# A cross-attention layer on eight cores: one program in a new order on all four engines

## What was changed

The set of loads and of matmuls stays the same. The order of the calls changes on all four engines, and so do the bank tables. Three score products of the first group come between the keys of that group, keys, values, scores and attention of the later groups are mixed more finely, and two of the four `project_ctx` go to the last part of the program. On TensorE `transpose_ctx(0)` now comes ahead of `prep_m(0)`, `project_ctx(0)` between the two `prep_m`, and `transpose_x(0)` behind two `keys`. Of the copies out of PSUM, 19 of keys are on ScalarE (17 before), 21 of values (20 before) and 11 of probabilities (7 before). Subtractions of the maximum on VectorE are those of tiles 0, 2, 3, 4, 6 and 7 (before 3, 4 and 7), and normalisations of probabilities there are those of tiles 0, 4, 5 and 7 (before 3 and 5); GpSimd has the others. Several additions of epsilon, normalisations of x, context and hidden tiles, and the small steps of the last part also change their engine. The helpers themselves are as before.

```diff
-X_AT = [(6, 0), (6, 1), (0, 3), (1, 3)]
-CTX_AT = [(2, 0), (7, 1), (7, 5), (7, 8)]
-XF_AT = [(5, 0), (5, 1), (3, 5), (6, 9)]
-M_AT = [((0, 0), (1, 0)), ((3, 0), (4, 0))]
-W_AT = [((3, 2), (5, 2)), ((4, 2), (2, 2))]
...
+X_AT = [(1, 1), (3, 1), (5, 9), (4, 9)]
+CTX_AT = [(0, 0), (5, 1), (3, 4), (2, 8)]
+XF_AT = [(3, 0), (5, 8), (7, 20), (1, 25)]
+M_AT = [((1, 0), (2, 0)), ((4, 0), (5, 0))]
+W_AT = [((0, 2), (7, 1)), ((4, 2), (6, 1))]
...
-KEYS_ON_ACT = [0, 1, 2, 3, 5, 7, 6, 8, 9, 13, 17, 18, 19, 20, 23, 24, 25]
-KEYS_ON_DVE = [4, 10, 11, 12, 14, 15, 16, 21, 22, 26, 27, 29, 30, 31, 28]
-VALUES_ON_ACT = [0, 1, 2, 3, 4, 6, 7, 8, 9, 13, 14, 18, 19, 21, 22, 23, 24, 26, 27, 29]
-VALUES_ON_DVE = [5, 10, 11, 12, 15, 16, 17, 20, 25, 28, 30, 31]
-PROBS_ON_ACT = [7, 4, 5, 8, 10, 12, 13]
-PROBS_ON_DVE = [2, 0, 1, 3, 6, 11, 9, 14, 15]
-ATTENDED = [1, 0, 3, 2, 4, 5, 6, 7]
+KEYS_ON_ACT = [1, 2, 0, 3, 5, 6, 8, 7, 13, 15, 14, 19, 17, 16, 21, 24, 30, 28, 31]
+KEYS_ON_DVE = [4, 10, 11, 9, 12, 22, 18, 23, 20, 29, 27, 26, 25]
+VALUES_ON_ACT = [0, 13, 3, 1, 11, 6, 9, 4, 2, 10, 12, 14, 24, 23, 26, 16, 17, 20, 30, 27, 31]
+VALUES_ON_DVE = [15, 7, 5, 8, 19, 18, 22, 21, 28, 25, 29]
+PROBS_ON_ACT = [2, 3, 0, 1, 4, 6, 8, 11, 9, 10, 14]
+PROBS_ON_DVE = [5, 7, 12, 13, 15]
+ATTENDED = [0, 1, 2, 3, 4, 5, 6, 7]
...
-            warm_up(); prep_m(0, None, None); transpose_ctx(0, None); prep_m(1, None, None); project_ctx(0, None)
-            transpose_x(0, None); keep_warm(3, KEYS_AT[0], None); keys(0, 0, None); keys(0, 1, m_out(0, 1))
-            keys(0, 2, m_out(0, 0)); keys(0, 3, m_out(1, 1)); keys(0, 4, ctx_out(0)); transpose_ctx(1, k_out(0))
-            keys(0, 5, m_out(1, 0)); keys(0, 6, k_out(1)); project_ctx(1, xf_out(0)); transpose_x(1, x_out(0))
-            keys(0, 7, k_out(2)); prep_v(1, k_out(3), k_out(4)); prep_v(0, k_out(5), xf_out(1))
-            keys(1, 0, ctx_out(1)); transpose_x(2, k_out(7)); keys(1, 1, x_out(1)); transpose_x(3, k_out(6))
-            keys(1, 2, k_out(8)); keys(1, 3, x_out(2)); keys(1, 4, k_out(9)); transpose_width(x_out(3))
-            keys(1, 5, k_out(10)); keys(1, 6, k_out(11)); keys(1, 7, k_out(12)); transpose_ctx(2, k_out(13))
-            scores(2, 0, width_out()); scores(0, 0, k_out(14)); scores(1, 0, k_out(15)); scores(1, 1, w_out(0, 1))
...
-            transpose_f(2, cross_probs_out(0)); ffn_down_part(4, (0, 1), h_out(4)); transpose_f(3, h4_out(1))
-            cross_up(0, gelu_out(7)); cross_scores(2, gelu_out(8)); cross_scores(3, down_out(3))
-            ffn_down_part(4, (2, 3)); cross_down(0, cross_out(1)); transpose_c(1, f_out(2)); transpose_f(4, f_out(3))
-            keep_warm(3, SELF_AT[1], gelu_out(9)); self_scores(1, gelu_out(9)); cross_scores(4, h4_out(0))
...
+            warm_up(); transpose_ctx(0, None); prep_m(0, None, None); project_ctx(0, None); prep_m(1, None, None)
+            keep_warm(3, KEYS_AT[0], None); keys(0, 0, None); keys(0, 3, None); transpose_x(0, m_out(0, 0))
+            keys(0, 1, m_out(0, 1)); keys(0, 2, m_out(1, 0)); keys(0, 4, ctx_out(0)); transpose_ctx(1, m_out(1, 1))
+            keys(0, 5, k_out(1)); prep_v(1, k_out(2), k_out(0)); prep_v(0, k_out(4), k_out(3))
+            transpose_x(1, xf_out(0)); keys(0, 6, x_out(0)); keys(1, 0, k_out(5)); scores(0, 0, ctx_out(1))
+            keys(1, 2, k_out(6)); transpose_width(x_out(1)); keys(0, 7, k_out(8)); keys(1, 3, s_out(0))
+            scores(1, 0, k_out(10)); keys(1, 1, width_out()); keys(1, 5, k_out(7)); keys(1, 7, k_out(11))
+            scores(1, 1, s_out(2)); keys(1, 4, k_out(13)); transpose_ctx(2, k_out(9)); keys(1, 6, w_out(0, 1))
+            scores(0, 1, k_out(15)); scores(2, 0, w_out(1, 1)); values(0, s_out(3)); values(1, w_out(0, 0))
+            values(4, k_out(14)); values(8, w_out(1, 0)); values(3, s_out(1)); values(13, v_out(0))
+            values(5, k_out(12)); values(15, ctx_out(2)); values(11, s_out(4)); values(9, v_out(13))
+            values(6, v_out(3)); values(7, v_out(1)); values(10, v_out(11)); values(2, v_out(15))
+            project_ctx(1, v_out(6)); transpose_probs(1, 0, v_out(9)); keys(2, 0, v_out(4)); keys(2, 3, v_out(7))
+            transpose_ctx(3, v_out(5)); keys(2, 6, v_out(2)); transpose_x(2, xf_out(1)); keys(2, 1, v_out(8))
...
+            transpose_f(4, h4_out(0)); cross_scores(3, down_out(3)); cross_scores(2, gelu_out(9))
+            project_ctx(3, down_out(4)); project_ctx(2, f_out(3)); cross_scores(4, f_out(2))
+            transpose_c(1, cross_out(1)); keep_warm(3, SELF_AT[1], f_out(4)); self_scores(1, f_out(4))
+            transpose_cross(2, cross_exps_out(3)); transpose_cross(3, cross_out(0)); cross_up(2, cross_exps_out(2))
+            transpose_cross(4, cross_exps_out(4)); transpose_self(1, c_out(1)); cross_up(3, xf_out(2))
+            transpose_c(0, xf_out(3)); keep_warm(2, CD_AT[2], cross_probs_out(2)); cross_down(2, cross_probs_out(2))
+            cross_up(4, self_exps_out(1)); self_attend(1, cross_probs_out(3)); cross_down(3, h4_out(2))
...
-            exp_table(); scale_bias(); m_high_half(0, 1); context_in(0); m_high_half(0, 0); keys_in(0)
-            m_high_half(1, 1); values_in(0); m_high_half(1, 0); keys_out(0, 0); keys_out(0, 1); keys_out(0, 2)
-            keys_out(0, 3); x_epsilon(add_epsilon, 2); context_in(1); keys_in(1); keys_out(0, 5); values_in(1)
-            keys_out(0, 7); queries_out(1); keys_out(0, 6); ctx_epsilon(add_epsilon, 3); keys_out(1, 0)
-            queries_out(2); keys_out(1, 1); queries_out(3); keys_out(1, 5); v_high_half(0, 1); v_high_half(1, 1)
...
+            ctx_epsilon(add_epsilon, 0); context_in(0); scale_bias(); keys_in(0); x_epsilon(add_epsilon, 0)
+            m_high_half(0, 0); m_high_half(0, 1); m_high_half(1, 0); m_high_half(1, 1); values_in(0)
+            ctx_epsilon(add_epsilon, 1); exp_table(); keys_out(0, 1); keys_out(0, 2); keys_out(0, 0); keys_out(0, 3)
+            xf_copy(0); keys_in(1); keys_out(0, 5); context_in(1); values_in(1); ctx_epsilon(add_epsilon, 2)
+            keys_out(0, 6); queries_out(1); keys_out(1, 0); keys_out(0, 7); v_high_half(1, 1); v_high_half(0, 1)
+            keys_out(1, 5); v_high_half(1, 0); ctx_epsilon(add_epsilon, 3); v_high_half(0, 0); keys_out(1, 7)
...
-            ctx_statistics(0); x_statistics(0); ctx_aggregate(0); x_aggregate(0); ctx_epsilon(add_epsilon, 0)
-            x_epsilon(add_epsilon, 0); normalise_ctx(dve, 0); bound_values(); m_low_half(0, 1); ctx_statistics(1)
-            m_low_half(0, 0); ctx_aggregate(1); kn_low_half(0); ctx_epsilon(add_epsilon, 1); m_low_half(1, 1)
-            x_statistics(1); vn_low_half(0); x_aggregate(1); m_low_half(1, 0); x_epsilon(add_epsilon, 1); xf_copy(0)
...
+            ctx_statistics(0); ctx_aggregate(0); x_statistics(0); x_aggregate(0); normalise_ctx(dve, 0)
+            bound_values(); kn_low_half(0); m_low_half(0, 0); m_low_half(0, 1); ctx_statistics(1); x_statistics(1)
+            m_low_half(1, 0); ctx_aggregate(1); m_low_half(1, 1); x_aggregate(1); normalise_ctx(dve, 1)
+            ctx_statistics(2); x_epsilon(add_epsilon, 1); ctx_aggregate(2); keys_out(0, 4); vn_low_half(0)
+            queries_out(0); x_statistics(2); max_weights(1, 0); kn_low_half(1); max_weights(1, 1); max_weights(0, 1)
+            max_weights(0, 0); widen_width(); bias_scores(0, 0); keys_out(1, 2); scale_weights(); keys_out(1, 3)
+            ctx_statistics(3); bias_scores(1, 0); normalise_ctx(dve, 2); x_aggregate(2); ctx_aggregate(3)
...
-            set_tail_constants(); ctx_deviation(0); x_deviation(0); scale_small_queries(); normalise_x(pool, 0)
-            set_centred(); ctx_deviation(1); normalise_ctx(pool, 1); x_deviation(1); x_deviation(2); residual(pool, 0)
-            normalise_x(pool, 2); x_deviation(3); ctx_deviation(2); normalise_x(pool, 3); ctx_deviation(3)
-            residual(pool, 3); residual(pool, 1); residual(pool, 2); scale_rows(); shift_scores(pool, 1)
-            shift_scores(pool, 0); shift_scores(pool, 2); normalise_probs(pool, 1); normalise_probs(pool, 0)
-            normalise_probs(pool, 2); ffn_bias(pool, 0); h_deviation(0); normalise_h(pool, 0)
-            normalise_probs(pool, 4); h_deviation(1); normalise_h(pool, 1); shift_scores(pool, 5)
-            shift_scores(pool, 6); normalise_probs(pool, 6); ffn_bias(pool, 2); h_deviation(2)
-            normalise_probs(pool, 7); f_deviation(1); f_deviation(0); f_gain(pool, 1); f_shift(pool, 0)
...
+            ctx_deviation(0); scale_small_queries(); x_deviation(0); normalise_x(pool, 0); ctx_deviation(1)
+            x_deviation(1); normalise_x(pool, 1); residual(pool, 1); scale_rows(); ctx_deviation(2)
+            set_tail_constants(); ctx_deviation(3); shift_scores(pool, 1); x_deviation(2); normalise_x(pool, 2)
+            normalise_probs(pool, 1); residual(pool, 0); set_centred(); normalise_probs(pool, 2); x_deviation(3)
+            normalise_x(pool, 3); residual(pool, 2); normalise_probs(pool, 3); shift_scores(pool, 5); h_deviation(0)
```

(133 more changed lines are left out.)

100 lines of the change are left out of this document (7 added, 93 removed).

## What the kernel has to compute

```python
qn, kn, vn = ln(x), ln(ctx), ln(ctx)                      # each with its own gain and shift
q, k, v = (einsum('btd,hed->bhte', z, W) for z, W in ((qn, Wq), (kn, Wk), (vn, Wv)))
p = softmax((q @ k.T + rel_bias[t - s]) / 8)
x1 = x + concat_heads(p @ v) @ fc_w.T + fc_b
y = x1 + gelu(ln(x1) @ W1.T + b1) @ W2.T + b2             # hidden width 512
# second layer: the queries come from y, the keys and values from the context
nX, nF = ln(ctx), ln(y)
a = softmax(nF @ nX.T / sqrt(128)) @ nX
c = gelu(a @ fc1.T + fc1_b) @ fc2.T + fc2_b               # 4 hidden units
nc = ln(c)
s = softmax(nc @ nc.T / sqrt(128)) @ nc
out = nF + gamma2 * (c + gamma1 * s)
```

## Baseline

| | |
|---|---|
| time, median of 3 runs | 145.02 us (144.79 to 145.21) |
| profiled execution, span of its slowest core (core 4) | 143.3 us |
| spans of the eight cores | 138.2, 143.2, 141.9, 143.2, 143.3, 138.3, 138.4, 139.6 us |
| TensorE matmuls busy, core 4 | 133.5 us (93%) |
| VectorE busy, core 4 | 116.7 us (81%) |
| ScalarE busy, core 4 | 87.1 us (61%) |
| GpSimd busy, core 4 | 66.3 us (46%) |
| chain that ended last, core 4 | TensorE 78%, VectorE 6%, issue 6%, DMA 5%, ScalarE 2% |

### Profiler output for the unedited kernel

How to read it: one execution, slowest core, us unless ns; L and a number is a source line. 1 busy time by engine, 2 the same in 40 slices (tenths; PEclk the granted TensorE clock), 3 DMA queues, 4 the chain that set the end, 5 groups by cost and what they waited for, 6 DMA issues and landing times.

```text
span 143.3 us, 4151 instructions; the slowest of 8 cores (138.2 to 143.3 us)
## 1 busy us (share of the span) xinstructions
PE 133.5 (93%) x1217; PEld 107.5 (75%) x1217; DVE 116.7 (81%) x312; ACT 87.1 (61%) x185; POOL 66.3 (46%) x87
## 2 busy tenths in 40 slices
PE   5499999999999999999999999999999999988890
PEld 5479999974566898675699835869998898767570
DVE  5658746999999989899689499989978677989872
ACT  3067378539479795027381106895548988997950
POOL 2975349940096095023304158350474722665930
PEclk9965599999999999999999999999999999999999
DMA  4899700000000000000000000000000000001003
GB/s 85 231 298 321 253 2 2 2 0 5 0 0 2 5 0 5 0 0 5 0 2 0 7 0 0 0 5 0 5 0 2 5 0 2 0 7 37 0 5 110
DMA packets 2966, 5.02 MB, mean 35 GB/s; under 512 B 381, under 2 KB 1410, under 8 KB 2946
## 3 DMA queue, kind: packets, MB, share of 16 engines
q1 hardware_dynamic: 2946, 4.77, 11.5%
HBM read 4.24 MB, written 0.52 MB: 33 GB/s over the span
## 4 chain that ended last, share of the span: by engine, by line
PE 78%; DVE 6%; issue 6%; DMA 5%; ACT 2%; SPq 1%; DVEq 1%; ACTq 0%
PE bank L663 14%; PE bank L696 10%; PE bank L676 10%; PE bank L646 6%; PE bank L647 6%; PE bank L648 6%; PE bank L686 5%; DMA hid<-in_heads_kq 5%; PE bank L717 4%; PE bank L726 4%; PE bank L583 1%; PE bank L597 1%; PE bank L633 1%; PE bank L573 1%; PE bank L813 1%
## 5 line engine op out<-in xcount | busy, mean ns | idle before, releaser
L646 PE MATMUL bank<-kn_hi,m_lo 128*128 128x256 f32 x64 | 20.1, 314 | 0.2 <-DVE kbuf L1213 0.2
L979 ACT ACTIVATE vbuf<-bank 128x512 f32<-128x512 f32 x20 | 11.9, 597 | 12.5 <-PE bank L663 12.0
L425 POOL TENSOR_TENSOR prob<-prob,b_rcp 128x1024 f32<-128x1024 f32 x6 | 11.3, 1904 | 17.7 <-DVE b_rcp L1248 17.7
L647 PE MATMUL bank<-kn_lo,m_hi 128*128 128x256 f32 x64 | 19.0, 296 | 0.0
L648 PE MATMUL bank<-kn_hi,m_hi 128*128 128x256 f32 x64 | 18.9, 295 | 0.0
L696 PEld LDWEIGHTS bank<-vbuf,probT 128*64 128x64 f32 x256 | 14.1, 137 | 1.7 <-issue 1.7
L971 ACT ACTIVATE kbuf<-bank 128x512 f32<-128x512 f32 x17 | 10.1, 601 | 8.6 <-PE bank L648 8.3
L696 PE MATMUL bank<-vbuf,probT 128*64 128x128 f32 x256 | 15.0, 274 | 0.2 <-DVE probT L1227 0.2
L676 PE MATMUL bank<-kbuf,qn 128*64 128x512 f32 x64 | 14.9, 596 | 0.0
L420 POOL TENSOR_TENSOR prob<-prob,b_mx 128x1024 f32<-128x1024 f32 x5 | 9.5, 1911 | 9.8 <-DVE b_mx L1240 9.8
L646 PEld LDWEIGHTS bank<-kn_hi,m_lo 128*128 128x128 f32 x64 | 13.2, 206 | 0.9 <-issue 0.8
(11 more groups left out here) (181 smaller groups left out, 334.9 us busy)
## 6 DMA issues: line engine op xcount, KB each, us to landing
xcs<-in_xc SPq DMA_DIRECT2D x4, 256.0 KB, 8.8
hid<-in_heads_kq SPq DMA_DIRECT2D x2, 512.0 KB, 6.2
hid<-in_heads_vf SPq DMA_DIRECT2D x1, 1024.0 KB, 10.3
...
```

The source lines that it names most:

```text
L425: engine.tensor_tensor(prob[:, t % PROBS], prob[:, t % PROBS], b_rcp[:, t, :].unsqueeze(2).to_broadcast((P, H, SEQ)), ALU.mult).then_inc(s ...
L646: mm(dst, m_lo[:, hp, par, :], kn_hi[:, g, :], start=True, stop=False)
L647: mm(dst, m_hi[:, hp, par, :], kn_lo[:, g, :], start=False, stop=False)
L979: activation(vbuf[:, s % VRING, n * HP // 2:(n + 1) * HP // 2, :], by_head(from_), ACT.Copy).then_inc(v_evac_act, 1)
```

## On the chip

The edit cost 4.3% of the run time.

The changed kernel takes 150.63 us (median of 4 runs, 150.51 to 151.98) against 145.12 us for the kernel before (median of 4): ratio 1.0426, 95% interval 1.0343 to 1.051. It is slower by 5.5 us; the range ended at 146.0 us. Some executions are longer because the cores of one die are granted a lower clock, by far the longest one of 169.18 us among the experiments, and all ratios leave such executions out.

The account below looks back on a forecast made before the run. The prediction took TensorE to bound the kernel over nearly its whole length. From 145.0 us it took 1.2 us (start) and 0.4 us (end) and added 0.5 us (new waits), giving 143.9 us, range 140.3 to 146.0 us.

Parts of the forecast that it names:

- A new order can at best keep this stretch and at worst open waits in it.: Core 1, 18 to 118 us: TensorE busy 99.48 of 100 us, matmuls unchanged, so only new waits could lose time.
- I charge 0.5 us for new waits.: Finer mixture of keys, scores, values and attention: less slack between a product and the copy freeing its bank; 0.5 us lost.
- the 1.22 us that the prediction used: Subtractions and normalisations: 1.90 us each on GpSimd, claimed to take 1.22 us each on VectorE.
- the five more operations on VectorE, about 6 us, are roughly paid back by seven copies given to ScalarE: Engine balance: five more subtractions and normalisations add about 6 us to VectorE, roughly offset by seven copies moved to ScalarE.
- 1.2 us gained at the start.: Way to core 1's first keys: 0.53 us of transposes and 0.94 us of projection taken off, 1.2 us counted.
- The larger chance that was left open: Start, slow cores: if the shorter wait also keeps TensorE fast, up to 5 us gained; possible, not counted on.
- Two projections moved into the idle time of the tail, 0.4 us gained.: End: TensorE busy 19.66 of 25.3 us, about 5.6 us idle; two projections move into it, some 0.4 us gained.
- The way to a slower kernel.: Mixed middle: TensorE waits on VectorE's queue of biases, maxima and copies by 2.5 us or more, 146.2 us; slower 0.26.

## Looking back

### Why the prediction was wrong

**The main cause: more changes between two forms of matmul.** From the first keys to the last attend, the middle, which is over two thirds of the span, the new order changes the form 37 times instead of 13: between matmuls on 128\*128 of the array (keys, transposes, feed-forward) and matmuls on 128\*64 halves (scores, values, attend), with two of each count into and out of products on 64\*128. It does so because it mixes these steps finely. With the kernel before changed in nothing but the places of seven steps of TensorE, so that it changes form 27 times, the time rose from 145.26 to 147.57 us (ratio 1.0188, 1.0127 to 1.0249), 0.165 us for each of the 14 changes. With 17 more changes from one kind of step to another, but always within one form, it stayed at 145.35 us (1.0011, 0.998 to 1.0041). On core 0, at the upper clock, this stretch of the changed kernel is 4.1 us longer than before (96.82 and 100.95 us). Work worth 0.6 us left it (two projections out, a pair of transposes in), so 4.7 us came in. The steps next to changes of form, each set against its own kind among neighbours of one form, account for 3.4 us more than before (5.3 us instead of 1.9 us), 0.14 us for each of the 24 changes; the other 1.3 us are waits (told below). The runs thus show a price of 0.14 to 0.17 us. That the changed kernel gets this part back with fewer changes was not shown: when fourteen of its steps were moved so that like steps stand together, the changes fell only to 33, new waits came, and it took 152.98 us.

The Trainium skill says that a change costs, in "TensorEngine Tiling (Array Packing)", section Key Properties: "Changing tiling mode (not just tile) drains the TensorE". The runs agree that each change has a price, the one above, and also with its "not just tile": scores, values and attend alternate between the two halves, and mixing them among themselves left the time at 145.35 us. Whether the drain is the whole of the price is not shown.

**"A new order can at best keep this stretch and at worst open waits in it."** This is the step that failed. The prediction took a stretch with TensorE busy 99.48 of 100 us as full, with idle time as the only way to lose, and so put the price of the order itself at nothing. The loss stands inside the busy time: after the change 98.78 us are booked as busy, with 901 matmuls in them instead of 939. The end of a matmul is modelled, so a matmul held up by a change of form overlaps the modelled end of its neighbour, and nothing names it as a wait. Nor does the change keep the set of matmuls in this stretch, as the prediction said: the two projections leave it.

**"I charge 0.5 us for new waits."** Right in kind, too small. The waits in the middle cost about 1.3 us by starts. The two largest take 0.4 and 0.5 us; the first can be followed to its source on core 0:

```profile
38.51 1.90 POOL L425 TENSOR_TENSOR prob<-prob,b_rcp 128x1024 f32<-128x1024 f32 x1 [1.71 <-DVE b_rcp L1249]
38.82 2.67 DVE L420 TENSOR_TENSOR prob<-prob,b_mx 128x1024 f32<-128x1024 f32 x1
40.37 1.72 POOL L466 TENSOR_TENSOR xcs<-xcs,rows 128x256 f32<-128x256 f32 x1
41.42 1.87 DVE L1222 COPY vbuf<-bank 128x512 f32<-128x512 f32 x3
42.24 0.36 PE L646 MATMUL bank<-kn_hi,m_lo 128*128 128x256 f32 x1 [0.22 <-DVE vbuf L1222]
```

The subtraction moved to VectorE takes 2.67 us here, not the 1.22 us that the prediction used, while GpSimd runs two operations of its own; the copies of the values come behind it, and a key product waits for its bank. Its predecessor started at 41.74 us, so it comes 0.50 us later, where neighbours follow after 0.12 us. Later in the same trace it is GpSimd that is slow, beside a normalisation on VectorE that keeps its 1.22 us:

```profile
72.96 1.22 DVE L425 TENSOR_TENSOR prob<-prob,b_rcp 128x1024 f32<-128x1024 f32 x1
73.19 2.75 POOL L420 TENSOR_TENSOR prob<-prob,b_mx 128x1024 f32<-128x1024 f32 x1 [7.58 <-DVE b_mx L1241]
```

In both places the operation that starts second is the long one. That the other engine holds it up is read from these overlaps; no run tested it. The step that the five more operations on VectorE, about 6 us, are roughly paid back by seven copies given to ScalarE did not hold either: VectorE is busy 120.9 us on core 4, not 116.7 us. What that costs shows only in the waits.

**1.2 us gained at the start.** Right on core 1: the context transposes fill the wait for the weights, and the first keys start 1.12 us earlier. Core 0 gains 0.62 us, and core 4, the slowest core in both profiles, nothing (14.06 instead of 13.92 us); why is open. The larger chance that was left open, that the slow cores keep their clock and win 5 us, did not come: on core 1 sixteen weight products still take 2.08 us, on core 0 1.16 us.

**Two projections moved into the idle time of the tail, 0.4 us gained.** Wrong in sign. The tail, from the last attend to the end, grew by 2.5 us on core 1 (29.8 to 32.2 us, rounded each). Its idle time was taken as room, but the waits there now lie so close together that the granted clock falls: behind a stretch with TensorE busy 1.70 of 3.70 us it is 0.50 for 3.4 us, and the 22 matmuls of transposes and products that TensorE starts there, on the chain that ends the kernel, run at half speed. Inside one execution of the changed kernel core 6, where the clock did not fall, needs 30.8 us for the tail and core 1 32.2 us, so 1.4 us go with the clock. With small matmuls on zeros put into these waits the clock stayed up, the tail took 30.8 us on core 1 as well, and the kernel took 148.70 instead of 150.63 us; 0.5 us of this gain of 1.9 us lie ahead of the tail and have no known cause. The kernel before has the upper clock in these steps. The Trainium skill, "TensorE: Matmul & The Clock Gate", section What's actually happening, calls the lower clock the default from which activity releases the engine; the trace agrees, with 0.50 behind the waits and 1.00 where they were filled.

The other 1.0 us of the longer tail stays open. The two projections take 0.98 us of TensorE in the chain there, and their copies stand in VectorE's queue; putting them back was not tried. Moving the step that waits longest behind three others gained nothing (150.54 us): a wait of 1.2 us turned up at the next transposes.

**The way to a slower kernel.** The prediction named one, TensorE waiting on VectorE's queue in the mixed middle, and put it at 146.2 us. The time went to that side, but mainly by another way, and 4.4 us further.

In sum, from 145.1 us, with the middle of core 0 and both ends of core 1: -1.1 (start), -0.6 (work out of the middle), +3.4 (changes of form), +1.3 (waits in the middle), +2.5 (tail, 1.4 of it the clock) gives 150.6 us.
